# The last batch's down maxima, root, spreads and scaling moved around the early lists

**Trace summary.** How to read it: one execution, slowest core, us unless ns; L and a number is a source line. 1 busy time by engine, 2 the same in 40 slices (tenths; PEclk the granted TensorE clock), 3 DMA queues, 4 the chain that set the end, 5 groups by cost and what they waited for, 6 DMA issues and landing times.

```text
span 421.9 us, 7464 instructions
## 1 busy us (share of the span) xinstructions
PE 326.0 (77%) x2056; PEld 207.4 (49%) x2057; DVE 261.1 (62%) x794; ACT 227.7 (54%) x373; POOL 254.7 (60%) x226
## 2 busy tenths in 40 slices
PE   0638747775669746883889999989989999999960
PEld 0626634464546634572655556445445555555520
DVE  3594998979988899938453632674654444443420
ACT  2777579975898869940166474544322332332330
POOL 1592579878698878861813965474544555555440
PEclk9856688979799688965799998999999999999996
DMA  8747443667157643222315576377556556767652
GB/s 283 243 139 241 166 153 101 217 231 254 47 155 244 221 131 99 99 102 103 103 30 99 83 179 120 60 183 139 105 89 116 103 101 108 122 125 119 110 74 25
DMA packets 33255, 57.20 MB, mean 136 GB/s; under 512 B 2956, under 2 KB 13452, under 8 KB 33228
## 3 DMA queue, kind: packets, MB, share of 16 engines
q0 software_dynamic: 8736, 20.77, 27.9%
q1 hardware_dynamic: 24492, 36.09, 25.4%
HBM read 38.11 MB, written 18.75 MB: 135 GB/s over the span
## 4 chain that ended last, share of the span: by engine, by line
PE 41%; DVE 8%; issue 6%; ACT 5%; DMA 1%; POOL 1%; POOLq 0%; DVEq 0%; ACTq 0%
PE bank L1541 10%; PE bank L1542 10%; PE bank L1547 10%; PE bank L1535 4%; ACT arena L1085 2%; PE bank L1570 2%; ACT arena L1079 2%; DVE bank L462 1%; PE bank L1434 1%; PE bank L1676 1%; DMA out<-arena 1%; PE bank L1427 1%; DVE arena L603 1%; PE bank L1417 1%; PE bank L1451 1%
## 5 line engine op out<-in xcount | busy, mean ns | idle before, releaser
L1391 POOL DMA_INDIRECT out<-arena x39 | 61.7, 1582 | 81.8 <-ACT arena L1215 33.8
L1427 PE MATMUL bank<-consts,arena 128*128 128x128 f32 x384 | 70.9, 343 | 31.5 <-ACT arena L1085 14.0
L1427 PEld LDWEIGHTS bank<-consts,arena 128*128 128x128 f32 x384 | 57.7, 177 | 43.4 <-issue 24.7
L1541 PE MATMUL bank<-w,arena 128*128 x156 | 60.2, 386 | 2.4 <-ACT arena L1170 1.5
L1542 PE MATMUL bank<-w,arena 128*128 x156 | 60.2, 386 | 0.0
L1175 ACT ACTIVATE arena<-bank 128x256 f32<-128x256 f32 x39 | 14.9, 382 | 77.4 <-PE bank L1547 77.4
L1370 POOL DMA_INDIRECT arena<-rows,arena x39 | 39.7, 1019 | 11.2 <-issue 10.2
L974 DVE COPY arena<-bank 128x256 int32<-128x256 int32 x39 | 16.5, 424 | 41.9 <-PE bank L1570 41.9
L1547 PE MATMUL bank<-w,arena 128*128 x156 | 40.0, 379 | 0.0
L1249 POOL TENSOR_TENSOR w<-arena,w 128x1024 f16<-128x1024 f32 (+1 forms) x16 | 34.4, 2158 | 5.1 <-ACT arena L1069 5.1
L462 DVE TENSOR_REDUCE bank<-bank 128x1 f32<-128x512 f32 x48 | 30.7, 692 | 5.2 <-PE bank L1427 4.1
(11 more groups left out here) (188 smaller groups left out, 693.2 us busy)
## 6 DMA issues: line engine op xcount, KB each, us to landing
arena<-in_L_ffn_w SPq DMA_DIRECT2D x24, 512.0 KB, 4.2
arena<-in_x SPq DMA_DIRECT2D x7, 1024.0 KB, 5.6
rows<-arena SPq DMA_DIRECT2D x4, 1056.0 KB, 4.5
arena<-in_fside_BxS2xS SPq DMA_DIRECT2D x4, 1024.0 KB, 6.3
out<-arena SPq DMA_DIRECT2D x4, 1024.0 KB, 7.1
arena<-in_ctx SPq DMA_DIRECT2D x4, 512.0 KB, 3.5
arena<-in_x SPq DMA_DIRECT2D x4, 256.0 KB, 3.2
arena<-rows,arena POOLq DMA_INDIRECT x39, 4.4
```

What stands on the lines that cost most here:

```text
L1391: pool.indirect_dma_start(out_rows, bass.IndirectOffsetOnAxis(list_s[:, g:g + 1], 0), yo[s], None, compute_op=ALU.add).then_inc(scattered[ ...
L1427: ins = nc.tensor.transpose(ps[:, i * P:(i + 1) * P], src[:, i, c * P:(c + 1) * P], ident)
L1541: nc.tensor.matmul(ps, lhs(0, c), rhs(c, 0), start=c == 0, stop=False)
```

**Timings so far.**

| what | value |
|---|---|
| median of three runs | 422.18 us |
| the profiled execution | 423.72 us |
| its span in the profile | 421.9 us |
| PE busy | 326.0 us (77%) |
| VectorE busy | 261.1 us (62%) |
| ScalarE busy | 227.7 us (54%) |
| GpSimd busy | 254.7 us (60%) |
| PE's share of the chain that ended last | 41% |

**Computes.**

```python
def _smooth_quant_linear(x, w):
    amax_x = jnp.max(jnp.abs(x), axis=0)
    amax_w = jnp.max(jnp.abs(w), axis=0)
    s = jnp.sqrt(jnp.maximum(amax_x, EPS) / jnp.maximum(amax_w, EPS))
    s = jnp.maximum(s, EPS)
    xs, ws = x / s, w * s
    x_scale = jnp.maximum(jnp.max(jnp.abs(xs), axis=-1, keepdims=True), EPS) / QMAX
    w_scale = jnp.maximum(jnp.max(jnp.abs(ws), axis=-1, keepdims=True), EPS) / QMAX
    x_q = jnp.clip(jnp.round(xs / x_scale), -QMAX, QMAX)
    w_q = jnp.clip(jnp.round(ws / w_scale), -QMAX, QMAX)
    return x_q @ w_q.T * x_scale * w_scale.T

def _expert_forward(xe, guw, dw):
    gate, up = jnp.split(_smooth_quant_linear(xe, guw), 2, axis=-1)
    return _smooth_quant_linear(jax.nn.silu(gate) * up, dw)
...
x = x + jnp.tanh(g_xattn[0]) * xattn(layernorm(x), fside_BxS2xS2_0, ctx_1024)
x = x + jnp.tanh(g_ffn[0]) * ffn(layernorm(x), w_router, w1, w3, w2)   # top 2 of 8 experts
```

**Modification.** PE turns the last batch's down weights in the last full step, ahead of the h products, in banks of the front's ring, and VectorE takes their maxima and the inverse there, ahead of the scaling of h. GpSimd takes the root and scales the down weights ahead of its waits for the gathers. PE spreads the scales ahead of the early lists' products, and VectorE makes them between the one-hots. The scaling of the last batch's activations stands behind the early lists and ahead of the first tile, their quantization between the first two tiles' weights' columns. The warm-up loop has 9 rounds in place of 12. ScalarE copies the second tile's turned rows ahead of the first tile's SiLU.

```diff
+DOWNS = [("d", c) for c in range(CF)]
+for n, u in enumerate(FRONT[:-NT] + DOWNS + FRONT[-NT:]):
+    r = n % FRONT_RING
+    LAST_PLACE[u] = (r, n // FRONT_RING + 1, len(range(r, len(FRONT), FRONT_RING)))
-for n, u in enumerate(u for u in BACK if u != ("slot", 0)):
+for n, u in enumerate(u for u in BACK if u not in [("slot", 0)] + DOWNS):
...
-        WARM = 12
+        WARM = 9
...
-            def b_max(b):
+            def b_dmax(b):
                 for c in range(CF):
                     absmax(b, ("d", c), dmax[:, c:c + 1])
                 inverse_max(b, dmax, dinv, dinv_done, [("d", c) for c in range(CF)])
+
+            def b_amax(b):
...
                     hot_codes(0)
+                if is_last(f):
+                    b_dmax(L)
                 if f is not None:
                     f_h(f)
...
                 taken(dve, L - 1, ("pre", 0))
-                for k in range(2):
-                    hot_slots(k)
-                    hot_codes(k)
+                hot_slots(0)
+                hot_codes(0)
+                b_s(L)
+                hot_slots(1)
+                hot_codes(1)
...
-            b_max(L)
+            b_amax(L)
             early_lists()
             early_turns()
-            b_s(L)
+            b_scale(L)
             dve.wait_ge(r_tables, 1)
             x_to_sbuf(0, 0)
+            quantize(L, ab, aiv, asc_done, aq_done)
             x_to_sbuf(1, 1)
-            b_scale(L)
             h_tile(0, 0)
-            quantize(L, ab, aiv, asc_done, aq_done)
...
-                if not is_late(g + 1):
+                if not is_late(g + 1) and g != 0:
                     x_turned(g + 1, 1 - s)
...
             x_turned(0, 0)
+            x_turned(1, 1)
             silu_high(0, 0)
...
+            clamp_root(L)
+            scale_d(L)
             pool.wait_ge(rows_st, 1 + 16 * L)
             pool.wait_ge(x1_st, 16 * L)
             pool.wait_ge(r_lists, 1)
...
-            clamp_root(L)
             gather(0, 0)
             gather(1, 1)
             gather(2, 2)
             gather(3, 3)
-            scale_d(L)
...
                     spread(f, ("ws", 0), wsc, O1 // P)
+                    if is_last(f):
+                        pe.wait_ge(d_ld, L * 16 + 16)
+                        turned(L, "d", d_in, CF)
...
-            pe.wait_ge(d_ld, L * 16 + 16)
-            turned(L, "d", d_in, CF)
             turned(L, "a", ab, CF, a_done)
             for i in range(NT):
                 taken(pe, L, ("h", i))
+            pe.wait_ge(s2_done, L * 2 + 2)
+            spread(L, ("s2", 0), s2v, CF)
+            spread(L, ("r2", 0), r2v, CF)
             make_slots(1, bank[3][:, 0:P])
...
-            pe.wait_ge(s2_done, L * 2 + 2)
-            spread(L, ("s2", 0), s2v, CF)
-            spread(L, ("r2", 0), r2v, CF)
             pe.wait_ge(r_tables, 1)
```

More of the change, by code:

```diff
@@ L343, in w_share, with is_last @@
             return range(O1 // P if first(f) else 1)
+        def is_last(f):
+            return isinstance(f, int) and f == B - 1
         def row_after(f):
@@ L758, in step_rows @@
                 if b is not None:
-                    b_max(b)
+                    b_dmax(b)
+                    b_amax(b)
                 if f is not None:
```

**Estimate beforehand.** No engine is full; a chain through VectorE, PE, GpSimd and PE's first turn bounds the stretch before the expert tiles. First turn 3.2 us earlier plus 1.3 us of wait gave 4.5 us; likeliest 418.0 us, range 416.7 to 420.4.

**Effect.** New time over old: 0.9939, so faster.

The kernel became faster: 420.05 us as the median (418.12 to 427.12) against 422.62 us for the kernel before, run beside it. The ratio is 0.9939, with a 95% interval of 0.991 to 0.9969, so the gain is 1.3 to 3.8 us, 2.6 us in the middle. The medians hold all executions; the ratios leave out those more than 1.5% above the fastest of their kernel. Single executions of both kernels scatter by several microseconds, more than the change is worth, so the traces are read by intervals within one trace and not by spans. The profiled execution of after took 419.77 us, its span 417.9 us.

What follows compares the result with a forecast made beforehand.

Steps and rivals of the forecast that it cites:

- The list 1.6 us earlier: On VectorE ahead of the lists: two down maxima leave, 1.9 us, spread scaling enters, 0.4 us; lists ready about 1.6 us earlier.
- GpSimd's root, 0.9 us off the way to the first gather,: Between lists and first gather: the root, 0.70 us and 0.2 us of issue, goes; gather out about 2.5 us earlier.
- The warm-up loop and the gather both at 202.7 us, the first turn 3.2 us earlier: Ahead of PE's first turn: gather landed and shorter warm-up ended near 202.7 us, so the turn starts about 3.2 us earlier.
- The second tile's wait of 1.48 us, worth 1.3 us,: Ahead of the second tile's products: ScalarE's copy before the first SiLU removes PE's 1.48 us wait, some 1.3 us gained.
- The clock: At the first products: the 4.0 us loop may end before the clock rises, 2.5 us for twelve products; four in ten.
- The down turns and maxima in the last full step: In the last full step: eight transposes, about 1.1 us, fit PE's 1.28 us wait; VectorE's maxima fit its idle time; nothing lost.
- The strongest way to a slower kernel: Low clock through the first two tiles' products, 5 us, and the h scaling's delay passed on, 1.3 us: 424 us; slower 0.04.

**Why the prediction was right, and which terms were off.**

The forecast was 418.0 us, 416.7 to 420.4, faster; measured were 420.05 us and a ratio of 0.9939 (0.991 to 0.9969). The direction holds. The time lies in the range, but 0.35 us from its upper end, and the size does not hold quite: the forecast's terms add up to 4.5 us (418.0 is 4.2 below the 422.18 us it started from), and 2.6 us came by the times, 2.34 by the traces. Two steps account for what the traces lack: the first turn came 1.10 us later than forecast, and the clock, which the sum left out, took back 1.05 us.

Times in this part count, where no others are named, from the first maximum that VectorE takes behind batch 2's ranks. Behind it come the one-hots and the list of gathered rows, which VectorE copies out ("the list"); GpSimd's first gather; PE's first turn, the transposes of the first gathered tile; the products of that tile and ScalarE's first SiLU; and the hidden turn, PE's transposes of that tile's hidden rows. The traces of the kernel before, of the changed kernel and of its variants are compared by these intervals.

**The main cause of the gain** is that VectorE's two maxima of the last batch's down weights left the way between the ranks and the lists. Moved alone, with everything else as before, they took the kernel to 0.994 of its time (0.9902 to 0.9979), the same as the whole change beside it (0.9946, 0.9908 to 0.9985); with them alone put back, the rest of the change took 1.0015 (0.9975 to 1.0054). The other parts are not worthless: with the warm-up loop left at twelve rounds of transposes the whole change reached the hidden turn at 20.95 us, 0.81 us ahead of the moved maxima alone (21.76); the loop of nine rounds gave that back (22.00). From the first maximum to the copied list the kernel took 10.16 us before and 7.99 us with them moved alone.

**The list 1.6 us earlier** came out as 1.41 us (10.16 to 8.75). The forecast's own terms, 1.9 us for the maxima less 0.4 for the spread scaling put between the one-hots, give 1.5. The moved maxima alone brought 2.17 us. The spread scaling cost 0.26 us of that, and another 0.50 us, which the forecast did not count, went where GpSimd's scaling of the down weights now runs beside the lists and one comparison takes 0.70 us in place of 0.30.

**GpSimd's root, 0.9 us off the way to the first gather,** was worth 0.18 us: this step failed. From the list's copy to the gather it was 1.31 us in the trace before, with the root in between (200.34 to 201.65 from the start of the span), and 1.13 us in that of the changed kernel without it (198.65 to 199.78). The chain of waits of the changed kernel shows what stands there now:

```profile
198.65 0.19 DVE arena L884
198.84 0.02 issue
198.86 0.04 POOLq L1379
198.90 0.87 issue
199.78 3.56 DMA arena<-rows,arena
```

For 0.87 us GpSimd waits for nothing that the profile names; before, the root ran in that time. What GpSimd does in it, no run showed. So the first gather went out 1.59 us earlier (11.47 to 9.88) and not 2.5.

**The warm-up loop and the gather both at 202.7 us, the first turn 3.2 us earlier:** this step failed with the one on the root. The loop ended at 202.1 us from the start of the span and the gather landed only at 203.4, so PE stood idle for 1.37 us, and the first turn was 2.10 us earlier and not 3.2 (15.67 to 13.57). Of the 2.10 us, 1.41 are the list, 0.18 the root, and 0.51 the way from the first gather to the first turn: 4.20 us before, where PE was still in its loop and the spreads when the gather had landed, and 3.69 us in the changed kernel, where PE waited for the gather. These 0.51 us may in part be chance, as the loop of the trace before was a slow one (5.33 us, against 4.70 to 4.87 us in three other traces with as many transposes).

**The second tile's wait of 1.48 us, worth 1.3 us,** held: 1.29 us. With ScalarE's old order back in the changed kernel, the wait was 1.48 us again, the hidden turn came 3.18 us behind the SiLU in place of 1.89, and the kernel took 0.9975 of before (0.9944 to 1.0006).

**The clock** was named as a doubt, that the shorter loop might end before the clock rises, at four in ten and 2.5 us, and left out of the likeliest sum. The low clock came in all four traces with nine rounds and cost 1.05 us in the first products of this one, but not in the way forecast: the clock did rise inside the shorter loop, at about 201.5 us, and fell again at about 205, behind PE's idle time (whether that or the shorter loop by itself lost it is not shown). With the twelve rounds put back the first turn came no later (13.56 us), the clock stayed at full, the first SiLU came 1.05 us earlier and the kernel took 0.9877 of before (0.9835 to 0.9919). That kernel and the changed one did not run side by side, and the intervals overlap; the traces, not the times, carry this step.

The sum that the traces give is 2.10 + 1.29 - 1.05 = 2.34 us up to the hidden turn, beside 2.6 us by the times.

**The down turns and maxima in the last full step** were forecast to cost nothing there, and cost little: the transposes took 1.14 us in PE's gap, VectorE still idled 3.33 us ahead of the logits, and from the step's first layer-norm statistics to the first maximum the changed kernel and its variants took at most 0.4 us more than the kernel before. Of the 5.96 us of idle time that the forecast read there, 1.43 were router products at half clock in that one trace.

**The strongest way to a slower kernel**, the low clock through two tiles, did not come: in the changed kernel the clock was back at full at 208.3 us, ahead of the second tile's products at 209.8.

**What to carry to other kernels.**

Look for work on the chain between two stages that depends on nothing of that chain, and put it into an earlier stage's idle time; here this one move alone gained as much as the whole change, since the parts beside it gave back what they won. When a stage is reached earlier, let the warm-up that bridges to it last until its data are there: here three rounds fewer saved no time and lost the clock. Before a short instruction counts as saved, see whether something that the profile does not name runs beside it.

**What the runs showed that was not expected.**

The granted clock rose and was lost again within a few microseconds: full at about 201.5 us, half at about 205, full at about 208.3 in the trace of the changed kernel, where PE idled for 1.37 and 1.12 us around the first turn; with twelve rounds and 0.19 us in place of the 1.37 it held.

The clock also differs between traces of one kernel. Behind the last batch's router products it was at half for some microseconds in six of the eight traces, not in the two of the changed kernel, and 1.7 us of the 4.0 between the two profiled spans are that; whether the change has a part in it was not tried. At the router products of batch 2, in the last full step, it fell while they ran in two of the eight, the kernel before (5.10 us for the 32 products) and one of the two traces of the changed kernel (5.28), and the products took 3.66 or 3.67 us in the others. So spans of single traces say little about a change of this size.
